# Third stage of a fused four-stage kernel: the mask spread over partitions and added by VectorE; the sign of the weights kept in PSUM

## What was changed

The row of mask values is spread over all 128 partitions once, in the last group of the second stage: four products of TensorE into PSUM, four copies of ScalarE into SBUF. The scores lose their mask product; VectorE adds the mask to the scores in PSUM in the instruction that takes their maximum. The sign of a weight chunk goes to PSUM (banks 0, 1 and 4, 5) in two halves instead of SBUF, and VectorE rounds from there, in two halves. TensorE gets waits before it uses those banks in the fourth stage.

```diff
-        mbias = sb("mbias", [1, B * S2], bf16)
+        mbias = sb("mbias", [P, B * S2], bf16)
...
+        def sign_banks(i):
+            return ps[:, 4 * i:4 * i + 2, :].rearrange("p a m -> p (a m)")
...
+            def mask_copy(e):                                  # ScalarE
+                act.wait_ge(mask_ps, e + 1)
+                nc.scalar.activation(mbias[:, S2 * e:S2 * e + S2], bank((2, 4, 5, 2)[e]), ACT.Copy).then_inc(mask_spread, 1)
...
             def b_group(g):                                    # ScalarE; g = 7 is the last
...
                 if not more:
                     act.wait_ge(valid_ps, 1)
                     nc.scalar.activation(valid[:, :], bank(6)[:, 0:B], ACT.Copy).then_inc(valid_r, 1)
+                    mask_copy(0)
                 b_silu(g, 5)
+                if not more:
+                    mask_copy(1)
...
                 b_high(g, 5)
+                if not more:
+                    mask_copy(2)
...
                 b_silu(g, 9)
+                if not more:
+                    mask_copy(3)
...
             def w1_sign(n):                                    # ScalarE
-                wait(act, w1_done, n - 1)
-                nc.scalar.activation(b_mark[u], w1raw[u], ACT.Sign, bias=thr[:, n // 4:n // 4 + 1]).then_inc(w1_mark, 1)
+                for i, done in enumerate((w1_first, w1_done)):
+                    wait(act, done, n)
+                    nc.scalar.activation(sign_banks(i), w1raw[u][:, 2 * D * i:2 * D * i + 2 * D], ACT.Sign,
+                                         bias=thr[:, n // 4:n // 4 + 1]).then_inc(w1_mark, 1)
...
             def round_weights(n, u, i):                        # VectorE
-                dve.wait_ge(w1_mark, n + 1)
-                wait(dve, w1_done, n - 1)
-                V.scalar_tensor_tensor(W1[:, n, :], w1raw[u], thr[:, i:i + 1],
-                                       b_mark[u], ALU.is_gt, ALU.min).then_inc(w1_done, 1)
+                for half, done in enumerate((w1_first, w1_done)):
+                    dve.wait_ge(w1_mark, 2 * n + half + 1)
+                    V.scalar_tensor_tensor(W1[:, n, 2 * D * half:2 * D * half + 2 * D], w1raw[u][:, 2 * D * half:2 * D * half + 2 * D],
+                                           thr[:, i:i + 1], sign_banks(half), ALU.is_gt, ALU.min).then_inc(done, 1)
...
             def c_body(k, u):                                  # VectorE
-                    V.tensor_reduce(c_sm[:, u, 0:1], bank(2 + u), AX.X, ALU.max, negate=True).then_inc(c_neg, 1)
+                    masks = mbias[:, S2 * (k // TPB):S2 * (k // TPB) + S2]
+                    V.tensor_tensor_reduce(out=bank(2 + u), in0=bank(2 + u), in1=masks, scale=1.0, scalar=LEAST,
+                                           op0=ALU.add, op1=ALU.max, accum_out=c_sm[:, u, 0:1]).then_inc(c_neg, 1)
                     dve.wait_ge(c_neg, 2 * k + 1)
-                    V.tensor_scalar(c_sm[:, u, 1:2], c_sm[:, u, 0:1], SM_SCALE, None, ALU.mult).then_inc(c_neg, 1)
+                    V.tensor_scalar(c_sm[:, u, 1:2], c_sm[:, u, 0:1], -SM_SCALE, None, ALU.mult).then_inc(c_neg, 1)
...
+            def mask_product(e):                               # TensorE, in the last group: 0 to 2 before the
+                wait(pe, mask_spread, e - 2)                   # fourth gate/up chunk, 3 after the eighth
+                M(bank((2, 4, 5, 2)[e]), one_bf[:, :], mbias[0:1, S2 * e:S2 * e + S2], start=True, stop=True).then_inc(mask_ps, 1)
...
             def scores(k, u):                                  # TensorE
-                M(bank(2 + u), one_bf[:, :], mbias[:, S2 * e:S2 * e + S2], start=True, stop=False)
+                if k == 0:
+                    pe.wait_ge(mask_spread, B)
...
                 if at(k, NT):
+                    pe.wait_ge(w1_done, 12)
                     q_turn(0)
                     readout(NT - 1, 1)
                     d_turn(1, 1)
-                    pe.wait_ge(w1_done, 12)
                     gate_up(0, 0, 0)
...
             def d_turn(j, u):
                 pe.wait_ge(d_xn_r, j + 1)
+                if at(j, 0):
+                    pe.wait_ge(w1_done, 11)
```

More of the change, by code:

```diff
@@ L22 @@
 MASKED = -1e30
+LEAST = -3e38
 ISQ_D, ISQ_I1 = float(D) ** -0.5, float(I1) ** -0.5
@@ L114, in fused_blocks @@
         b_tmp = [cut(80 + 2 * u, 512) for u in range(2)]
-        b_mark = [cut(16 + 4 * u, 1024, bf16) for u in range(2)]
         w1raw = [cut(24, 2048), cut(84, 2048)]
@@ L175, in fused_blocks @@
         w1_mark, w1_done = sem("w1_mark"), sem("w1_done")
+        w1_first = sem("w1_first_half")
+        mask_ps, mask_spread = sem("mask_row_product"), sem("mask_spread")
         prep, ones_r, mask_r, wdq_r, eye16 = (
@@ L1167, in mask_rows @@
                 V.tensor_reduce(vrow[:, :], mrow[:, :].rearrange("p (e m) -> p e m", e=B), AX.X, ALU.max).then_inc(mask_r, 1)
-                V.tensor_scalar(mbias[:, :], mrow[:, :], 1.0, -MASKED, ALU.subtract, ALU.mult).then_inc(mask_r, 1)
+                V.tensor_scalar(mbias[0:1, :], mrow[:, :], 1.0, -MASKED, ALU.subtract, ALU.mult).then_inc(mask_r, 1)
             def weight_scales():
@@ L1693, in b_group @@
                     M(bank(6)[:, 0:B], one_f, vrow[:, :], start=True, stop=True).then_inc(valid_ps, 1)
+                    for e in range(B - 1):
+                        mask_product(e)
                 gate_up_b(g, 3)
@@ L1706, in b_group @@
                 gate_up_b(g, 7)
+                if not more:
+                    mask_product(B - 1)
                 gate_up_b(g, 8)
@@ L1732, in scores @@
                         for part in (high, low):
-                            last = M(bank(2 + u), rows[u][:, b, :], part[:, 0, b, :], start=False,
+                            last = M(bank(2 + u), rows[u][:, b, :], part[:, 0, b, :], start=(b == 0 and rows is c_xhT and part is high),
                                      stop=(b == KD - 1 and rows is c_xlT and part is low))
```

## The computation

```python
def _L1_xattn_ref(hidden_states, memory_tokens, memory_mask):
    scores = jnp.einsum('bsd,bmd->bsm', hidden_states, memory_tokens) * scale
    scores = jnp.where(memory_mask[:, None, :], scores, -1e30)
    attn = jax.nn.softmax(scores, axis=-1)
    readout = jnp.einsum('bsm,bmd->bsd', attn, memory_tokens)
    return jnp.where(jnp.any(memory_mask, axis=-1)[:, None, None], readout, 0)

def weight_quant(w):                       # fourth block, gate, up and down weights
    scale = jnp.clip(jnp.mean(jnp.abs(w)), 1e-5)
    return jnp.clip(jnp.round(w / scale), -1.0, 1.0) * scale
...
x = x + _L1_xattn_ref(_layernorm(x), ctx_2048, mask_BxS2_bk0)
x = x + _L1_ffn_ref(_layernorm(x), L1_ffn_w_gate, L1_ffn_w_up, L1_ffn_w_down)
```

## Where the time went without the edit

| what | value |
|---|---|
| time, median of 3 | 722.65 us (722.41 to 723.34) |
| span of the profiled execution | 719.6 us |
| TensorE matmul busy | 654.6 us (91%) |
| VectorE busy | 587.3 us (82%) |
| ScalarE busy | 468.7 us (65%) |
| GpSimd busy | 392.7 us (55%) |
| chain that ended last, by engine | PE 44%, DVE 26%, ACT 9%, issue 8%, POOL 6%, DMA 5% |
| ScalarE copy of a PSUM bank, 128x512 to float16 (L876) | 593 ns |
| period of a tile in the third stage, steady part | 7.33 us |

### Its profile

The page is one execution under the profiler, slowest core; times in us unless marked ns, Lnnn a source line. Parts: engine busy times, 40 slices in busy tenths (PEclk is TensorE's granted clock), DMA queues, the critical chain, the costliest instruction groups (busy, mean ns, idle before and its releaser), DMA issues.

```text
span 719.6 us, 12514 instructions
## 1 busy us (share of the span) xinstructions
PE 654.6 (91%) x4067; PEld 374.6 (52%) x4098; DVE 587.3 (82%) x1358; ACT 468.7 (65%) x949; POOL 392.7 (55%) x291
## 2 busy tenths in 40 slices
PE   1688899999999999997999999887999999999996
PEld 0365566666666676842434444443544545544543
DVE  6889899999998887376676774788999989999875
ACT  3737567766776655367778732566787788778744
POOL 2023122324132313257998951079999999899970
PEclk9999999999999999999999999999999999999999
DMA  9971333324231323629999931434556655665621
GB/s 221 260 239 23 82 97 81 108 84 111 67 111 23 111 66 81 235 53 274 247 298 209 235 66 23 87 70 88 108 103 118 131 102 104 136 126 106 114 60 45
DMA packets 173132, 88.22 MB, mean 123 GB/s; under 512 B 150547, under 2 KB 152595, under 8 KB 172053
## 3 DMA queue, kind: packets, MB, share of 16 engines
q1 hardware_dynamic: 167188, 71.94, 43.7%
q10 hardware_dynamic: 3408, 11.27, 4.8%
q0 software_dynamic: 2480, 4.33, 3.3%
HBM read 51.20 MB, written 4.19 MB: 77 GB/s over the span
## 4 chain that ended last, share of the span: by engine, by line
PE 44%; DVE 26%; ACT 9%; issue 8%; POOL 6%; DMA 5%; SPq 1%; POOLq 0%; DVEq 0%; ACTq 0%
PE ps L1807 10%; PE ps L1661 7%; PE ps L1733 7%; PE ps L1751 6%; DMA arena<-arena 4%; PE ps L1676 4%; DVE X L1095 3%; DVE arena L1185 2%; PE ps L1787 2%; POOL arena L535 2%; POOL arena L536 2%; DVE y_sm L1490 2%; PE ps L1879 2%; ACT arena L862 2%; PE ps L1847 2%
## 5 line engine op out<-in xcount | busy, mean ns | idle before, releaser
L1661 PE MATMUL ps<-arena 128*128 128x256 f16 x1408 | 159.9, 273 | 10.4 <-DVE arena L1185 6.7
L463 POOL TENSOR_TENSOR arena<-arena 128x256 f16<-128x256 f32 x88 | 57.7, 676 | 180.4 <-ACT arena L634 180.0
L1661 PEld LDWEIGHTS ps<-arena 128*128 128x128 f16 x1408 | 135.7, 98 | 35.5 <-DVE arena L1185 10.4
L535 POOL TENSOR_TENSOR arena<-arena 128x1024 f32<-128x1024 f32 x44 | 103.7, 2358 | 43.7 <-DVE arena L1464 39.3
L1807 PE MATMUL ps<-arena 128*128 128x512 bf16 x486 | 116.9, 383 | 10.5 <-ACT arena L833 7.7
L536 POOL TENSOR_TENSOR arena<-arena 128x1024 f32<-128x1024 f32 x44 | 104.0, 2363 | 0.0
L1807 PEld LDWEIGHTS ps<-arena 128*128 128x128 bf16 x512 | 48.1, 98 | 69.0 <-DVE arena L1456 9.9
L1676 PE MATMUL ps<-arena 128*128 128x512 f16 x352 | 80.1, 384 | 3.5 <-POOL arena L463 3.5
L627 ACT ACTIVATE arena<-ps,gs 128x256 f32<-128x256 f32 x88 | 40.7, 466 | 52.5 <-PE ps L1661 52.5
L1879 PE MATMUL ps<-arena 128*128 128x512 bf16 x251 | 59.1, 379 | 2.0 <-ACT arena L906 1.8
L1733 PE MATMUL ps<-arena 128*128 128x512 f16 x256 | 59.7, 387 | 0.0
(11 more groups left out here) (158 smaller groups left out, 1211.2 us busy)
## 6 DMA issues: line engine op xcount, KB each, us to landing
arena<-in_ctx_t SPq DMA_DIRECT2D x7, 1024.0 KB, 6.3
arena<-in_wg_t SPq DMA_DIRECT2D x16, 256.0 KB, 3.8
arena<-in_wu_t SPq DMA_DIRECT2D x16, 256.0 KB, 4.4
arena<-in_wd_t SPq DMA_DIRECT2D x16, 256.0 KB, 4.9
arena<-in_ctx_n SPq DMA_DIRECT2D x4, 1024.0 KB, 9.8
arena<-in_wu_t ACTq DMA_DIRECT2D x4, 1024.0 KB, 6.4
arena<-in_wd_t ACTq DMA_DIRECT2D x4, 1024.0 KB, 6.0
out_x<-X SPq DMA_DIRECT2D x16, 256.0 KB, 2.6
```

Source lines behind the costliest of these rows:

```text
L463: nc.gpsimd.tensor_tensor(hl[:, c, at:at + 2 * P], b_h[n % 4], hh[:, c, at:at + 2 * P], ALU.subtract).then_inc(b_hl_r, 1)
L535: nc.gpsimd.tensor_tensor(b[:, :, 0, :], a[:, :, 0, :], a[:, :, 1, :], ALU.add).then_inc(d_bfp, 1)
L1661: last = M(bank(n % 2)[:, 2 * P * i:2 * P * i + 2 * P], W[:, b, c * P:c * P + P], part[:, b, at:at + 2 * P], start=(b == 0 and part is xhT ...
```

## A guess before measuring

TensorE was taken to set the pace where the change acts. 4.3 - 1.3 - 0.1 = 2.9 us gain, less 0.3 us for copies delaying a SiLU, gave 720.0 us, range 718.0 to 722.1.

## Measured

About level: a run takes 0.44% less time than it did.

The whole change takes 719.23 us (median of 5 runs, 717.63 to 720.00), the kernel before beside it 722.41 us (5 runs). The ratio is 0.9956, with a 95% interval of 0.9941 to 0.9970: faster by 3.2 us. A second set, 12 runs on another occasion beside 23 of the kernel before, gave 719.96 against 722.48 us, ratio 0.9970 (0.9958 to 0.9982). The span of the profiled execution is 718.2 us, against 719.6 before. Medians here count every run; the ratios leave out two slow ones, 731.51 us of the kernel before and 731.42 us of the kernel with the mask half alone, whose mean granted clock was 0.984 and 0.981 of full speed against about 0.99 in the others.

What follows compares the result with a forecast made beforehand.

Steps and rivals of the forecast that it cites:

- mask steps saved: Third stage, TensorE: the mask product leaves the chain of thirteen tiles at 0.32 to 0.39 us each, about 4.3 us.
- spreading the mask: Last group of the second stage: four added mask products on busy TensorE, 0.32 us each, cost 1.3 us.
- the longer maximum: VectorE's maximum grows from 692 to perhaps 750 ns; only the last tile's chain sees it, 0.1 us.
- 0.3 us for copies: Second stage, last group: ScalarE's four copies of 0.6 us mostly fit idle time; 0.3 us allowed for delaying a SiLU.
- 0.32 us per tile: Third stage: one mask product per tile in the chain of waits, 0.32 us beside 3.56 us for sixteen score products.
- thirteen steps: Third stage: sixteen tiles' mask steps, less one hidden behind a wait and two ahead of the late landing; 4.3 us.
- two mask steps are lost ahead of a late landing: Third stage: removing two mask steps only lengthens TensorE's stall, about 1.3 us, on transposes that landed after 9.54 us.
- the side remark: Third stage: GpSimd's low half may fall from 2979 towards 1154 ns; otherwise GpSimd bounds next, near the 7.33 us period.

Runs made afterwards that it cites:

- the mask half alone: Whole change, but the sign of the weights back in SBUF and rounding in one piece: 721.29 us, ratio 0.9976 to the kernel before; again 720.43 us, ratio 0.9955.

## Review

### Why the prediction was right, and where its steps were off

The prediction said 720.0 us: 4.3 us of mask steps saved, 1.3 us paid for spreading the mask, 0.1 us for the longer maximum, 0.3 us for copies. Measured were 719.2 us, and 720.0 us in a second set, against 722.4 and 722.5 us for the kernel before.

**The main cause is TensorE's product of the mask row, inside a stage that TensorE paces.** With that product gone and the sign of the weights left in SBUF, the kernel took 720.4 us beside 720.0 us for the whole change and 722.5 us before, measured side by side. A second mask product per tile made it 2.2 us slower. The sign in PSUM alone changed nothing that can be measured: ratio 1.0005, interval 0.9980 to 1.0031.

**"0.32 us per tile" was too small.** The step was read from the chain as 0.32 us; the tile's period fell from 7.33 to 6.91 us, by 0.42 us. The scores behind it shrank too, from 3.56 to 3.45 us for sixteen products. A second equal product behind the first cost 0.22 us, as each score product does (3.45 / 16). So half of what one mask product cost was its place between two streams of other products: in the trace TensorE's weight load for it began 0.42 us after the end of the load ahead of it, and the next load 0.23 us after the end of its own. The prediction counted thirteen steps, sixteen less three that a wait for DMA hides; at 0.42 us they are 5.5 us, where it had 4.3 us.

**That two mask steps are lost ahead of a late landing was right.** A context load stands in the queue before the transposes of one tile, whose landing took 9.54 us before and 9.22 us after, and the prediction had TensorE wait longer there by the two mask steps saved just before. The two traces of the change alone seem to deny it: the wait was 1.3 us before and 1.4 us after, and from the readout of tile 0 to that landing the trace gained 2.0 us where 1.0 us was forecast. But this landing differed from trace to trace. TensorE's wait there was 1.3, 0.3 and 0.8 us in three traces with one mask product per tile (the kernel before, with the sign in PSUM alone, with the spreading alone), and 1.4, 1.8, 1.7 and 1.8 us in four without it (the whole change and the kernel with the sign left in SBUF, each twice): 0.9 us more in the mean, which is two steps of 0.42 us. From the start of tile 3's readout, through the two steps, to the end of the wait it took 15.6 us in the mean of either set.

**Two terms were missing, and took back part of the gain.** The first is early in stage three, where TensorE waits for the first tiles' transposes. It waited 5.0 us there against 4.4 (0.4 us of that is the mask step of tile 1, which such a wait hides), the scores that follow ran at a granted clock of 0.57 against 0.70 of full speed (a mean over the stretch), and they took 0.70 us longer than before with their mask step. What set the clock there is not shown. The other traces differ in the size of this: in the four without the mask product the wait was 5.0 to 5.4 us and the clock behind it 0.57, 0.58, 0.54 and 0.68; in the three with one product per tile the wait was 4.1 to 5.1 us and the clock 0.67 to 0.70; with two it was 4.4 us and 0.56. The second is at the other end: the chain shows 3.33 us from the issue of the last transpose to the last readout, against 2.49. That is 0.8 us more, in all four traces without the mask product (3.32 to 3.42 us) and in none of the four with it (2.49 to 2.55 us; the fourth is that of the kernel with a second mask product). The chain puts this on the transpose, but its traffic on the DMA engines ended about 2.0 us after the issue in both kernels (share 0.50 before and 0.58 after in the 0.2 us up to there, 0.02 in the next 0.2 us). What TensorE waited for is not shown. In each of the four traces, and in none of the others, one packet of the instruction queue q14 (0.01 MB) falls between the issue of the last transpose and that readout, 1.4 to 1.5 us ahead of the readout; no run tested whether it is the cause.

The stretches of stage three, in the two traces of the change and in the means of all traces that can be compared, three with one mask product and four without (in the third stretch two with it, as the trace of the spreading alone has a wait of 4.74 us there), against the prediction's terms:

| stretch of stage three (start before, start after) | gain, the two traces | gain, the means | forecast |
|---|---|---|---|
| first scores to first readout (318.42, 321.18) | -0.6 us | -0.3 us | 0.8 us |
| to the readout after the late landing (336.22, 339.55) | 2.0 us | 1.3 us | 1.0 us |
| to the end of the last scores (374.20, 375.49) | 3.5 us | 3.4 us | 2.6 us |
| to the last readout (433.56, 431.35; ends 442.55, 441.17) | -0.8 us | -0.8 us | -0.1 us |
| sum | 4.1 us | 3.6 us | 4.2 us |

The forecasts of the single stretches are rounded. Less the 1.1 us of the spreading, 3.0 us are left by the two traces and 2.5 us by the means; the medians gave 3.2 and 2.5 us. Between single traces the first stretch varies by up to 1.7 us, so that its loss is the least certain of the four.

**The costs.** The last group of stage two grew by 1.09 us in the trace, of which 0.99 us are the four products; 1.3 us had been forecast. The copies fit into ScalarE's idle time, as said: with the spreading alone, 128 products around the copies took 14.20 us against 14.09 (0.3 us had been set aside for this), and the kernel was 0.9 us slower by the medians. The longer maximum was to cost 0.1 us in the last tile's chain, and cost nothing there. It takes 700 + 142 ns where 750 was forecast, and ScalarE's exponential of the last tile started 0.98 us after the start of the maximum against 0.91 us before. But the transposes of that tile wait for TensorE's readout two tiles earlier: they were issued 5.21 us after the last scores in both kernels, over 1 us after GpSimd had finished the tile's low half.

**GpSimd: the side remark was right.** The prediction held that its low half of the probabilities would come down to the equal subtraction's time with no effect on the end, and that without that GpSimd would be the next bound at nearly the same period. It fell from 2979 to 1232 ns (1161 ns for the equal one). With the sign of the weights left in SBUF and the mask product gone it stayed at 2831 ns, GpSimd needed 6.93 us per tile, stood in the chain for the first tiles, and the period was still 6.90 us. In the trace of the kernel before, the twelve subtractions that began 0.14 to 0.29 us after the start of a rounding of VectorE, which then had the chunk and the sign in SBUF, took 3.06 to 3.22 us each. With the sign in PSUM alone they took 1.16 us, with the rounding running beside each from its start to its end. The rounding in halves came with that step; no run has the one without the other.

The mechanism was right: the mask step was in TensorE's pace and its removal is the gain. That the sum came out right is in part luck, because errors of opposite sign nearly cancelled: 1.2 us too little for thirteen steps, and nothing for the last readout and for the lower clock early in the stage. In a trace alone the change would have looked like 1.4 us, as the profiled execution was 1.6 us behind before the change acts at all, most of it lost at 70 to 90 us, where the granted clock was 0.70 against 1.00 for ten of them.

### What to carry to other kernels

Where TensorE was without a gap, a small product between two large streams cost 0.42 us, though its row in the chain was 0.32 us and a second one behind it cost 0.22 us: take the difference of two periods, not its row in the chain. Work that went from such an engine to ones with idle time (VectorE in the pass that it makes anyway, ScalarE between two of its waits) cost nearly nothing there: nothing on the path for the longer maximum, 0.1 us for four copies. Relief of an engine that had slack, though it more than halved an instruction (2979 to 1228 ns), brought nothing that could be measured, neither alone (ratio 1.0005) nor once the period had fallen to that engine's own (medians 0.47 us apart). Before comparing two spans, subtract what they differ by at the point where the change begins. A stretch that ended on a DMA landing differed between traces of kernels that are the same there (TensorE's wait at its end was 0.3, 0.8 and 1.3 us in the three with one mask product per tile); two traces were not enough to judge it.

### What the runs showed of the hardware

In the kernel before, from 331 to 430 us, a subtraction of 128x512 on GpSimd took 1.15 to 1.16 us in the twelve cases of L492, which had no rounding of VectorE beside them. It took 3.20 to 3.22 us in the eleven of L497 that began 0.14 to 0.16 us after the start of a rounding of 128x2048 with chunk and sign in SBUF, which itself took 2.34 us. Two earlier ones, beside a subtraction of 128x1024 on VectorE with both inputs in SBUF for 1.07 and 1.13 us, took 2.09 and 2.14 us. With the sign in PSUM alone it took 1.16 us beside roundings of 128x1024 of 1.27 us each. In both traces of the mask half alone one subtraction began 0.2 us ahead of such a rounding with both in SBUF: it took 1.16 us, and the rounding 3.10 us.

A mask product with one row of weights (1 by 128) and 512 columns cost TensorE 0.42 us per tile between streams of full products, and 0.22 us behind an equal one.

VectorE's addition with maximum in one instruction, with an output of 128x512 to PSUM, took 700 ns against 692 ns for the maximum alone, and 142 ns more as an instruction of its own to read the result.

The transposes by DMA of a tile landed 2.42 and 2.49 us after their issue at 315.86 and 440.01 us of the kernel before, and 9.54 us after it where a context load was queued ahead. In two of the eight profiled executions one landed so late that TensorE waited 2.69 and 4.74 us, both right behind the readout that follows the late landing. In the longer case the DMA engines were little busy before the issue (share 0.26 from 376.20 to 379.35 us) and busy again during most of the wait (share 1.18 from 380.40 to 384.00 us). Why is not known, and no run was made on it.
